# Other ownership of PSUM banks, and another table of times, in a four-layer cross-attention kernel

**Trace summary.** The page is one execution under the profiler, slowest core; times in us unless marked ns, Lnnn a source line. Parts: engine busy times, 40 slices in busy tenths (PEclk is TensorE's granted clock), DMA queues, the critical chain, the costliest instruction groups (busy, mean ns, idle before and its releaser), DMA issues. The chain is left out here.

```text
span 1311.5 us, 26242 instructions
## 1 busy us (share of the span) xinstructions
PE 1133.9 (86%) x9456; PEld 843.0 (64%) x9456; DVE 835.6 (64%) x2388; ACT 540.2 (41%) x1088; POOL 470.3 (36%) x470
## 2 busy tenths in 40 slices
PE   2899999888799999999998999998888678888765
PEld 1555555555577777777776778776766466766555
DVE  2345666476787766777678766778656766666432
ACT  1125222233346555565455555564453233334221
POOL 3123231421454334343346334344333533333332
PEclk9999999787799999989999999998998689888887
DMA  2333344243642234422453244323221422222000
GB/s 67 68 85 73 83 86 98 67 107 105 161 97 79 72 101 107 106 69 77 109 128 102 71 101 109 84 71 90 72 73 48 116 72 73 63 71 63 17 17 8
DMA packets 109832, 107.03 MB, mean 82 GB/s; under 512 B 25208, under 2 KB 95880, under 8 KB 108936
## 3 DMA queue, kind: packets, MB, share of 16 engines
q1 hardware_dynamic: 109704, 105.35, 31.6%
HBM read 74.81 MB, written 29.83 MB: 80 GB/s over the span
## 5 line engine op out<-in xcount | busy, mean ns | idle before, releaser
L1150 DVE TENSOR_REDUCE peak<-bank 128x1 f32<-128x320 f32 (+1 forms) x608 | 308.3, 518 | 188.2 <-PE bank L741 182.6
L741 PE MATMUL bank<-stacks 48*128 48x64 bf16 (+2 forms) x1280 | 195.1, 248 | 15.6 <-DVE peak L1150 13.5
L1004 ACT ACTIVATE p_lat<-bank 128x512 f32<-128x512 f32 x288 | 164.4, 595 | 98.2 <-PE bank L782 72.8
L1382 POOL TENSOR_TENSOR h_t_lo<-h_full,h_t_hi 128x512 fp32r<-128x512 f32 x96 | 123.0, 1281 | 120.0 <-DVE h_t_hi L1246 120.0
L741 PEld LDWEIGHTS bank<-stacks 97*128 97x128 bf16 (+1 forms) x1280 | 77.4, 102 | 89.9 <-issue 42.9
L630 PE MATMUL bank<-y_t_hi,w_hi 128*128 128x256 f32 x384 | 120.7, 314 | 10.1 <-POOL y_t_lo L1376 6.4
L630 PE MATMUL bank<-w_hi,h_t_hi 128*128 128x256 f32 x384 | 120.1, 313 | 4.8 <-POOL h_t_lo L1382 4.8
L631 PE MATMUL bank<-y_t_lo,w_hi 128*128 128x256 f32 x384 | 112.4, 293 | 0.0
L782 PE MATMUL bank<-stacks 99*128 99x256 bf16 x512 | 103.1, 287 | 10.7 <-ACT p_ctx L1004 6.6
L632 PE MATMUL bank<-y_t_hi,w_lo 128*128 128x256 f32 x384 | 111.9, 291 | 0.0
L1297 POOL TENSOR_TENSOR c_t_lo<-c_raw,c_t_hi 128x256 fp32r<-128x256 f32 x32 | 23.2, 725 | 240.7 <-DVE c_t_hi L1022 240.7
(11 more groups left out here) (146 smaller groups left out, 2841.7 us busy)
## 6 DMA issues: line engine op xcount, KB each, us to landing
stacks<-k_terms SPq DMA_DIRECT2D x192, 80.0 KB
q_terms<-q_term SPq DMA_DIRECT2D x192, 64.0 KB
stacks<-q_terms SPq DMA_DIRECT2D x64, 192.0 KB
w_raw<-in_w SPq DMA_DIRECT2D x38, 256.0 KB, 3.1
stacks<-q_terms SPq DMA_DIRECT2D x64, 128.0 KB
k_terms<-k_term SPq DMA_DIRECT2D x96, 80.0 KB
x_in<-y_out SPq DMA_DIRECT2D x24, 256.0 KB, 3.5
xc<-x_in SPq DMA_DIRECT2D x24, 256.0 KB, 3.0
```

The costliest lines, as they stand in the source:

```text
L741: last = pe.matmul(tile(S0, use)[:, i * cfg.keys:(i + 1) * cfg.keys], stack_q(s)[0:cfg.ks, h0 + i, t * P:(t + 1) * P], stack_k(s)[0:cfg.ks ...
L1004: act.activation(exponents(cfg, n).rearrange("p a s -> p (a s)"), tile(T0, n)[:, :], ACT.Exp)\
L1150: dve.tensor_reduce(peak[:, t, h0:h0 + cfg.spu], src, AX.X, ALU.max).then_inc(peak_done, 1)
L1382: pool.tensor_tensor(h_t[1][:, 2 * n:2 * n + 2, :], h_full[:, n % 2, :, :], h_t[0][:, 2 * n:2 * n + 2, :].bitcast(F32), ALU.subtract)\
```

**Old kernel.**

| what | value |
|---|---|
| time, two runs | 1306.83 and 1314.47 us, median 1310.65 |
| profiled execution | 1313.42 us, its span 1311.5 us |
| granted TensorE clock, mean | 0.919 |
| PE busy | 1133.9 us (86%), 9456 matmuls |
| DVE busy | 835.6 us (64%) |
| ACT busy | 540.2 us (41%) |
| POOL busy | 470.3 us (36%) |

**Reference program.**

```python
# x: (8, 256, 256) f32, ctx: (8, 64, 256), D = 256
def layer0(x, ctx):            # 32 query heads, 8 key/value heads, head size 8, 64 keys
    q, k, v = x @ Wq + bq, ctx @ Wk + bk, ctx @ Wv + bv
    out = softmax(q k^T * 8**-0.5 + mask) v @ Wo + bo
    return layernorm(out + x) * gamma + beta
def layer1_and_2(ctx, x):      # 16 heads of 16, keys and values from [ctx rows, x rows]: 320 keys
    q = x @ q_w + q_b;  k, v = split([ctx, x] @ kv_w + kv_b)
    a = softmax(mask(q k^T / 16)) v @ out_w + out_b + x
    return gelu(rmsnorm(a) @ w1 + b1) @ w2 + b2 + x          # w1: 256x1024, w2: 1024x256
def layer3(x, ctx):            # 16 heads of 16, 64 keys, layer norm before and after
    q = layernorm(x) @ q_w + q_b;  k, v = ctx @ k_w + k_b, ctx @ v_w + v_b
    h = softmax(mask(q k^T * 0.25)) v @ cproj_w + cproj_b + x
    return h + gelu(layernorm(h) @ fc_w + fc_b) @ proj_w + proj_b
```

**Modification.** Three things change together. The banks of A0, O0 and the first part of M0 (turning of the head outputs, turning back, projection) become one pool of two, (4, 5); the rest of M0 (turned norm output, both MLP products) becomes N0 with banks (6, 7) of its own. S and transposed scores keep two each. Which bank a use gets is no longer its number within the sequence modulo the ring: `bank_places` walks TensorE's program order once and hands out the banks of each pool in turn, across sequences and layers. And all numbers of `TIMES` are replaced; the period of 65 and the work of every unit stay as they were.

```diff
+        self.first_use = {("A", unit): (A0, self.a_use[use]) for unit, use in
+                          [("turn", "x")] + [(name, name) for name in ("ctx k", "q", "k", "v", "ctx v")] if use in self.a_use}
+        self.first_use.update({("S", "score"): (S0, 0), ("O", "st"): (T0, 0), ("O", "values"): (O0, 0),
+                               ("M", "divide.turn"): (M0, 0), ("M", "back"): (M0, self.m_back),
+                               ("M", "proj"): (M0, self.m_proj), ("M", "norm.turn"): (N0, self.m_nt),
+                               ("M", "mlp1"): (N0, self.m_h)})
...
-S0, T0, O0, A0, M0 = 0, 2, 4, 5, 6
-RING = {S0: 2, T0: 2, O0: 1, A0: 1, M0: 2}
+S0, T0, O0, A0, M0, N0 = range(6)
+BANKS = {S0: (0, 1), T0: (2, 3), O0: (4, 5), A0: (4, 5), M0: (4, 5), N0: (6, 7)}
...
-def slot(stage, n):
-    return stage + n % RING[stage]
+def bank_places(order):
+    place, turn, held = {}, {}, {}
+    for stage, unit, s, n in order:
+        use = None if stage == "W" else s.cfg.use_of(stage, unit, n)
+        if use:
+            ring = BANKS[use[0]]
+            i = turn[ring] = turn.get(ring, -1) + 1
+            key = (s.layer, s.k) + use
+            place[key] = ring[i % len(ring)], i // len(ring) + 1, held.get((ring, i - len(ring)))
+            held[ring, i] = s, use
+    return place
...
         def wait_free(eng, s, stage, n):
-            before = n - RING[stage]
-            if before < 0:
-                s = s.before(1)
-                if s.cfg is None:
-                    return
-                before = max(m for m in range(s.cfg.uses[stage]) if slot(stage, m) == slot(stage, n))
-            which, count = read_out(s.cfg, stage, before)
-            eng.wait_ge(which, after(which, s, count))
+            _, _, before = place[s.layer, s.k, stage, n]
+            if before:
+                b, (ring, use) = before
+                which, count = read_out(b.cfg, ring, use)
+                eng.wait_ge(which, after(which, b, count))
...
# TIMES, the lines that matter here (layer 0, layers 1 and 2, layer 3)
-    "A turn":          (  7.752,   7.385,  11.755),
-    "A q":             ( 10.390,  10.496,  18.298),
-    "S score":         (  2.565,   0.301,   4.538),
-    "S score+":        (  3.847,   0.972,   6.775),
-    "O group+":        (  5.123,   4.026,   4.321),
-    "O st":            ( -3.766,   2.999,  -4.918),
-    "O st+":           (  2.615,   0.768,   0.345),
-    "M divide.turn":   (-28.416, -24.513,  -2.408),
-    "M back":          (  0.926,   1.679,   0.459),
-    "M proj":          (  8.855,   5.648,   6.215),
-    "M norm":          ( 22.048,   9.382,   7.488),
-    "M norm.turn":     (-20.326,  14.722,  12.947),
-    "M mlp1":          ( 57.325,  18.969,  23.417),
-    "M mlp1+":         (  0.010,   1.508,   1.786),
-    "M mlp2":          ( 82.682,  25.158,  39.838),
-    "M mlp2.out":      (126.934,  53.736,  57.257),
+    "A turn":          ( 16.122,   6.964,  13.966),
+    "A q":             ( 32.757,  14.616,  27.565),
+    "S score":         (  6.108,  -2.709,  11.860),
+    "S score+":        (  5.758,   1.748,  12.839),
+    "O group+":        (  7.766,   8.237,   8.243),
+    "O st":            (-11.788,  -1.067,   1.005),
+    "O st+":           (  6.605,   1.548,   3.866),
+    "M divide.turn":   (-17.128, -18.678, -20.332),
+    "M back":          ( -7.181,  -4.921, -10.861),
+    "M proj":          ( -0.828,   2.725,  -1.010),
+    "M norm":          (  4.865,  10.925,  11.029),
+    "M norm.turn":     (-58.090,  22.454,  21.161),
+    "M mlp1":          ( 15.883,  31.063,  36.232),
+    "M mlp1+":         (  4.199,   3.069,   3.472),
+    "M mlp2":          ( 77.852,  42.550,  49.039),
+    "M mlp2.out":      ( 50.323,  59.369,  67.599),
```

More of the change, by code:

```diff
@@ L104, in score_use, with use_of @@
         return n + (n >= self.neg_use(0))
+    def use_of(self, stage, unit, n):
+        if (stage, unit) == ("S", "score"):
+            return S0, self.score_use(n)
+        if (stage, unit) == ("S", "neg.turn"):
+            return S0, self.neg_use(n)
+        if (stage, unit) == ("M", "mlp2"):
+            return None if n else (N0, self.m_out)
+        if (stage, unit) in self.first_use:
+            ring, first = self.first_use[stage, unit]
+            return ring, first + n
+        return None
     def neg_use(self, half):
         return self.s_uses + 1 if half else self.s_uses // 2 + (2 if self.latent else 1)
-S0, T0, O0, A0, M0 = 0, 2, 4, 5, 6
-RING = {S0: 2, T0: 2, O0: 1, A0: 1, M0: 2}
+S0, T0, O0, A0, M0, N0 = range(6)
+BANKS = {S0: (0, 1), T0: (2, 3), O0: (4, 5), A0: (4, 5), M0: (4, 5), N0: (6, 7)}
 LAYERS = [
@@ L158 @@
[L158 to L167, removed]
@@ new lines @@
+    "A ctx.hi":        ( -6.734,  -2.059,  -2.962),
+    "A ctx.lo":        (  3.270, -10.508,  10.019),
+    "A ctx k":         ( -0.622,   1.044,  13.705),
+    "A ctx k.act":     ( -1.839,   1.652,  15.545),
+    "A norm":          (-44.540, 244.198,   2.253),
+    "A norm+":         (  5.390,   2.406,   0.028),
+    "A turn":          ( 16.122,   6.964,  13.966),
+    "A turn.act":      ( 12.290,   7.324,  15.575),
+    "A turn.hi":       ( 18.272,   8.942,  20.932),
+    "A turn.lo":       ( 11.499,   7.785,  22.514),
@@ new lines @@
+    "A q":             ( 32.757,  14.616,  27.565),
+    "A q.act":         ( 30.646,  15.800,  42.926),
+    "A q.term":        ( 37.562,  21.519,  34.014),
+    "A q.store":       ( 31.320,  17.414,  22.275),
+    "A q.store+":      (  2.542,   4.044,   2.551),
+    "A q.term+":       (  2.744,   2.207,   1.581),
+    "A k":             ( 12.884,  21.450, -34.488),
+    "A k.act":         (-27.363,  23.154,  50.154),
+    "A v":             ( 19.638,  27.498, -115.404),
+    "A v.out":         (-70.175,  34.469,  15.274),
@@ new lines @@
+    "A k.h":           ( 13.108,  27.154,  35.339),
+    "A k.r":           ( 21.285,  29.332,  26.791),
+    "A k.m":           ( 19.179,  34.588,  45.957),
+    "A k.l":           ( 37.976,  42.331,  42.916),
+    "A k.store":       ( 15.991,  22.593,  21.617),
+    "A k.store+":      (  7.162,   3.539,   4.556),
+    "A load":          ( 65.772,  33.346,  70.535),
+    "A load+":         (  6.692,   5.701,  12.976),
+    "A ctx v":         ( 60.085,  56.632,  36.285),
+    "A ctx v.act":     ( 61.300,  59.595,  55.537),
@@ new lines @@
+    "S score":         (  6.108,  -2.709,  11.860),
+    "S score+":        (  5.758,   1.748,  12.839),
+    "S max":           (  9.332,  -1.219,  20.203),
+    "S neg":           ( 35.569,  26.761,  42.407),
+    "S neg+":          ( 15.039,  30.422,  18.897),
+    "S neg.turn":      ( 35.076,  33.033,  43.038),
+    "S neg.out":       ( 38.676,  33.707,  49.419),
+    "S neg.load":      ( 30.486,  33.115,  53.022),
+    "O group+":        (  7.766,   8.237,   8.243),
+    "O st":            (-11.788,  -1.067,   1.005),
@@ new lines @@
+    "O st+":           (  6.605,   1.548,   3.866),
+    "A mask":          ( 15.627,  -3.523,  -4.655),
+    "A mask.hi":       ( 18.572,   3.482,  84.908),
+    "A mask.lo":       ( 35.557,  29.922, -47.447),
+    "O exp":           (-10.919,  -0.615,   2.512),
+    "O values":        (  3.381,   9.245,   9.626),
+    "O out":           (  4.744,  12.283,  13.276),
+    "M again":         (-49.480, -43.501, -46.859),
+    "M residual":      (  3.619,   0.719,  -0.746),
+    "M divide.turn":   (-17.128, -18.678, -20.332),
@@ new lines @@
+    "M divide.turn+":  (  1.347,   0.042,   2.321),
+    "M divide":        (-13.846, -17.252, -12.678),
+    "M back":          ( -7.181,  -4.921, -10.861),
+    "M back.act":      (-21.748,  -4.998,   1.792),
+    "M back.hi":       ( -9.249,  -0.186,   2.240),
+    "M back.lo":       (-13.278,  -8.070,  -9.870),
+    "M proj":          ( -0.828,   2.725,  -1.010),
+    "M proj.out":      (  3.223,   6.402,   4.827),
+    "M residual2":     (-66.212,  -8.531,   7.644),
+    "M norm":          (  4.865,  10.925,  11.029),
@@ new lines @@
+    "M norm+":         (  0.995,   0.554,   0.162),
+    "M norm.turn":     (-58.090,  22.454,  21.161),
+    "M norm.act":      ( 33.771,  24.899,  26.408),
+    "M norm.hi":       ( 93.922,  28.064,  29.028),
+    "M norm.lo":       ( 20.245,  23.111,  26.061),
+    "M mlp1":          ( 15.883,  31.063,  36.232),
+    "M mlp1+":         (  4.199,   3.069,   3.472),
+    "M mlp1.act":      ( 33.909,  46.212,  51.367),
+    "M mlp1.hi":       (-12.936,  35.621,  43.045),
+    "M mlp1.lo":       ( 26.103,  42.999,  33.163),
@@ L216 @@
+    "M mlp2":          ( 77.852,  42.550,  49.039),
+    "M mlp2+":         (  4.336,   1.564,   1.989),
+    "M mlp2.out":      ( 50.323,  59.369,  67.599),
+    "M store":         ( 38.780,  97.234,  78.934),
+    "M gamma":         ( 31.811,  -6.463,  77.527),
+    "M beta":          ( 33.369,  85.607, 127.416),
 }
@@ L583, in read_out, with tile, full @@
             return x_new, ALL
-        def tile(stage, n):
-            return banks[slot(stage, n)]
+        def tile(s, stage, n):
```

(87 more changed lines are left out.)

113 lines of the change are left out of this document (33 added, 80 removed).

**Forecast.** TensorE, busy 86% of the span, was taken as the bound; only its idle time and clock could change. 1310.65 - 27 - 13 - 20 + 15 gave about 1265 us, with 1220 to 1318 us holding it 8 times in 10.

**Outcome.** New time over old: 0.962, so faster.

The changed kernel takes 1265.6 us (median of 11 runs) against 1313.6 us (median of 10) before: a ratio of 0.962, 95% interval 0.958 to 0.967. Its profiled execution took 1269.15 us, with a span of 1267.4 us.

What follows compares the result with a forecast made beforehand.

Steps and rivals of the forecast that it cites:

- The two waits of layer 3: Layer 3: TensorE's waits for the norm and before the projection, 40.5 us in all; two thirds gone, -27 us.
- The waits of layers 1 and 2: Layers 1 and 2: waits of scores, transposed scores and head outputs, 25.8 us in all; half gone, -13 us.
- The clock: Layer 3, about 200 us of TensorE work: granted clock rises by half the gap from 0.80 to 0.96, some -20 us.
- The coupling of stages by the shared pool: Projections, head outputs and output projection alternate over two banks, so late readers delay other stages; +15 us including the drain.
- the drain: End of the kernel: the last sequence drains over a longer table; part of the +15 us.
- The rival: Layers 1 and 2: pool adds 1.5 us per sequence (+48), old waits give -22, no clock gain; slower by over 2%: 0.15.

**Why the prediction was right.**

It forecast 1265 us, faster by over 2% with a chance of 0.55, from a TensorE that is the bound and loses idle time in layer 3. Measured were 1265.6 us. The total is closer than its terms, and that is luck.

The main cause of the 48 us: TensorE, which has the same 9456 matmuls, idles less, 140.8 us instead of 177.6 in the profiled executions. Some 31 of these 37 us went behind 1000 us, nearly all in layer 3, where an output leaves every 30.8 us instead of every 35.9. It takes the new order and the new banks together, as the kernels between the two show:

- The new banks with the old order took 1326.3 us, 1.25% more than before (interval 0.76 to 1.74). An output of layer 3 left every 37 to 38 us.
- The new layer-3 order in the old banks took as long as before (ratio 0.9994, interval 0.9949 to 1.0039). An output of layer 3 left every 34.3 us, and from the first to the last it took 222.5 us instead of 242.2, but the first came 18.5 us later, as the old order of layer 2 goes over into the new one with a loss.
- The same layer-3 order in the new banks is 1.04% faster (0.42 to 1.66), though the first output of layer 3 came 27 us later than before: from the first to the last it took 199.8 us.
- With the orders of the other layers new too, the first output of layer 3 is 2 us earlier than before, and the kernel is 3.8% faster.

The order lays other sequences' work between dependent steps. In the old banks TensorE, running that order, waits 11.6 us behind 1000 us for a bank that the MLP's result still holds and 12.3 us for one that the MLP's first product holds; in the new ones these waits are none and 5.1 us. That points to the two banks kept for the MLP; they were not tried apart from the pool for the rest.

Point by point:

- **The two waits of layer 3, put at -27 us.** The wait for the norm's output went from 25.4 to 7.7 us and the one before the projection from 15.1 to 1.9 us: -30.9 us. Size right. That the whole of layer 3 gained as much is luck: the other waits there fell by 22 us, and two new ones, 22.0 us, took that back. The reason given, that a longer distance holds more independent work, is only half of it. Widening the norm's distance alone, with the old banks and the rest of the old order, took 20 us off that wait and made the kernel 1.05% slower (0.18 to 1.91): the units were only shifted against each other, and the wait of the matmuls with the values for the head outputs' copy rose from 3.2 to 24.3 us. Narrowing it in the changed kernel cost 3.5%, about 46 us, of which the norm's own wait shows 2.
- **The waits of layers 1 and 2, put at -13 us.** This term failed. Of the three waits, 25.8 us in all, the head outputs' wait for the MLP's result went (5.7 us to none), and the one for the exponentials stayed (6.6 to 7.3 us). The scores' wait for VectorE's maxima grew from 13.5 to 20.0 us, although the table nearly doubles the scores' pitch. TensorE's idle time from 280 to 1000 us went from 53.1 to 48.9 us. The even stretches gained: 1.5 us idle instead of 3.5 from 760 to 880 us, and the first four outputs of layer 2 left 38.4 to 38.7 us apart instead of 40.3 to 41.8, with the new banks and the old order 40.8 to 40.9. What took it back are two single waits of 5.7 and 4.8 us while the next layer's weights are loaded and split. The forecast also read idle time of 3 of every 80 us from one full stretch; the mean of these layers was 5.9.
- **The clock, put at -20 us.** Mis-sized. It took 0.80 from one stretch of layer 3; the mean granted clock behind 1000 us was 0.84 and rose to 0.87. TensorE's busy time there fell by 12.6 us (233.5 to 220.9), with 31 more matmuls in it. Ahead of 1000 us, with 31 fewer, it rose by 5.3 us, and the mean clock fell from 0.94 to 0.92. Over the whole it fell by 7.3 us. The matmuls of one line of the dense products (L631, now L664) went from a mean of 304 ns (89.85 us, 296 of them) to 293 ns (100.42 us, 343) between 1000 and 1240 us, but their median is close to 280 ns in both kernels. The Trainium skill, in "TensorE: Matmul & The Clock Gate", section "Part 1: The HAM clock gate (the "warmup" mystery)", says that the gate follows how busy the array has recently been; the trace agrees in sign (0.84 at 75% busy, 0.87 at 83%), and shows that it is a small term here.
- **The coupling of stages by the shared pool, put at +15 us together with the drain.** The banks alone cost 1.25%, about 16 us, and in that kernel a turning to features waits 21.7 us for a bank of the head outputs. In the changed kernel this wait is 0.7 us: the cost came with the old order and not with the new one. The drain cost nothing: the last intervals in layer 3 went from about 33 to 26 us.
- **The rival, 1337 us,** had the pool's waits fall on layers 1 and 2. With the old order in layer 3 a loss of this size happens, but elsewhere: new banks and the new orders of layers 0 to 2 alone took 1359.7 us, 3.5% more than before, and the first output of layer 3 left 50 us later than in the changed kernel, most of it lost at the change from layer 2 to layer 3.

The step that failed is the adding up of separate effects, besides the two mis-sized terms. Forecast were -27 in layer 3, -33 from the other waits and the clock, +15 for coupling and drain. The profiled executions give -31.5 us of idle time behind 1000 us, -5.3 us of idle time ahead of it, and -7.3 us of busy time. So some 20 us too much were counted in the second group, and 15 us of cost that did not come and 4 us more of gain in layer 3 made up for it. Nearly all of the forecast gain was put down to the new order, and the kernel with the old banks and layer 3's new order gains nothing as a whole.

What stays open: how much the orders of layers 0 to 2 give by themselves in the old banks, and the whole new order in the old banks; neither was run. From the kernels that ran, the orders of layers 0 to 2 are worth -2.8% with the new layer-3 order (0.9896 to 0.9621) and +2.2% with the old one (1.0125 to 1.0346). A large part of that is the change from layer 2 to layer 3. With the new order in layer 3 alone the first output leaves at 1094.0 us, with all orders new at 1064.8 us. The kernels with mixed orders also had four to nine units moved by hand there, so that they do not lock, and what these moves cost was not measured. Which pair of units makes the difference was not isolated.

**What to carry to other kernels.**

In a kernel whose engines run fixed interleaved orders, do not price a gap by itself: independent work is one stock, and what fills one gap has left another. Shifting one stage by 4.6 of 65 units moved this kernel by 3.5%, and almost none of it showed in the wait beside the shift. Order and buffer ownership are one decision; here the banks alone cost 1.25% and layer 3's order alone gave nothing as a whole, and the two together gained, so a part that does not pay alone is not yet refuted. Where neighbouring layers are ordered by different tables, look at the hand-over first: in the old banks it took the 20 us that layer 3's new order had given.

**What the runs showed of the hardware.**

The largest wait left in layer 3 has no releaser in the list of waits ("issue", 1.9 us once per sequence, 12.8 us in all). The order of time of the kernel after shows it:

```profile
1123.70 0.63 PE L809 MATMUL bank<-stacks 99*64 99x256 bf16 x8
...
1124.19 1.28 ACT L1039 ACT_TABLE_LOAD   x1 [4.94 <-PE bank L809]
...
1125.49 1.09 ACT L1039 ACTIVATE p_ctx<-bank 128x512 f32<-128x512 f32 x2
...
1126.18 0.64 PE L842 MATMUL bank<-p_ctx,va_ctx 128*32 128x256 f32 x8 [1.86 <-issue]
```

ScalarE goes from the MLP's function to the exponential, loads its table for 1.28 us only when the transposed scores are there, and TensorE waits for the exponentials behind it. ScalarE had been idle for 4.94 us ahead of the load; a kernel that loads the table in that time was not run. Every kernel with the new layer-3 order has these seven waits (12.6 or 12.8 us), the kernel before has one. The Trainium skill, "ScalarE: Activation LUTs", section "What ACT_TABLE_LOAD costs", gives 1283 ns for the load, and the trace has 1283 ns as the mean of all 46. It adds about 1380 ns of drain for a switch; in the four lines above ScalarE had been idle ahead of the load, and the exponential started 1.30 us after the load did.
